# V times transposed weights as three fp32r products of split operands, with V split one sequence per step

## Chip, cores and metric

One Trainium2 chip, one core. The metric is the device time of one execution in microseconds (us), the median of three runs.

## The reference, cut to what matters

A gated block with two attention layers and two feed-forward layers on x of 8 sequences of 128 tokens by 512, fp32. The part in question is the second attention: 32 query heads in 8 groups of 4, head size 128, keys and values from a context of the same shape.

```python
qg = q.reshape(bs, N_KV_HEADS, g, s, D_K)
scores = jnp.einsum('bhgqd,bhkd->bhgqk', qg, k) / scale
masked = jnp.where(mask[:, None, None].astype(bool), scores, -1000000000.0)
w = jax.nn.softmax(masked, axis=-1)
out = jnp.einsum('bhgqk,bhkd->bhgqd', w, v)
out = out.reshape(bs, N_Q_HEADS, s, D_V).transpose(0, 2, 1, 3).reshape(bs, s, N_Q_HEADS * D_V)
return out @ wo
```

After it comes the last layer: a base linear layer (W_base, b_base) plus eight LoRA experts weighted by a sparsemax router.

## The kernel before, in words

The kernel has three stages, each a block of five instruction streams. The first makes keys and values (written to HBM), and the first attention; the second is the quantized feed-forward layer; the third, from about 348.7 us of the span, is the second attention and the last layer. The change touches the third alone.

The third stage runs 64 steps n = 8g + b over head group g (8) and sequence b (8). Two steps of a window of 16 come ahead of a loop of three windows, and the last window is written out to step 67, where the last layer is worked in. Each engine has its own function `step(k, j, last)` with n = 16k + j, and works strictly in the order written there. The engines meet by semaphores. One step spreads a sequence over three steps: scores of sequence n, transposes of the weights and the V product of n-1, output projection of n-2, and rotary queries of unit n+5 (4 sequences of one head).

fp32 operands that are to be multiplied fast are split in a high part rounded to fp32r (`_hi`, a copy by ScalarE) and the rest (`_lo`, a subtraction by VectorE), and `product3` (L164 to L168) adds three fp32r products: hi hi, hi lo, lo hi. The queries and the output projection work so. Scores (L1475) and the V product (L1488) are fp32 products, recorded as two matmuls each.

The order of a step on each engine, with lines:
- TensorE (`step`, L1499): scores (L1475, into c_s), queries (`product3`, 12 matmuls, into c_q), transposes of pn (L1482, into c_pt), projection (`product3`, 12 matmuls, into c_o), V product `weigh_v` (L1488, into c_ot). In steps 50 to 54 chunk and router transposes (L1533, L1539) follow.
- VectorE (L1355): [wb_lo, L1360, steps 51 to 54], oT_lo (L1347), mask (L1333), maximum and its negative (L1336, L1338), subtractions of weight splits (L121, L1327), reciprocal (L1343), r_cos (L149), residual (L1352), rotation (L155), in the last window layer norm statistics, base and xT_lo.
- ScalarE (L1271): [wb_hi, L1280], wq_hi and wo_hi (L117, L1252), four exponentials (L1258), two swaps (L138, L139), pT's copy `back` (L1265), oT_hi (L1269). In step 1 alone `back` comes ahead of the exponentials.
- GpSimd (POOL): pn (L1212), r_sin (L144); after step 0 the first wo_lo (L1243); in the last window the bias (L1223, L1230).
- SP issues all transfers in order: at the stage's start the router weights, next query and output weights, lora_A, lora_B and the biases (L1181 to L1185); then for each group the K and V load once the group before has begun (L96, L97), and weights.

Queries end with unit 63 in step 58. The last layer's router and LoRA weights are split in step 60 (L1305, L1383).

The V product's waits and order before:

```python
pe.wait_ge(s_pTc, m + 1)
need(pe, s_olo, m)
pe.matmul(b_ot[:, :], v_sb[:, g2, b, :], pT[:, :, :], start=True, stop=True).then_inc(s_oT, 1)
```

Of the kernel before, what the change touches and what calls it, by code (L numbers as in the profile page):

```python
# [14 lines left out]
P = 128  # L15
B = 8
# [20 lines left out]
def build(nc, x, ctx_in, mask, g_xattn, g_ffn, w_gate, w_up, w_down, wq, wk, wv, wo,  # L37
# [5 lines left out]
    with root:  # L43
# [996 lines left out]
        with ExitStack() as st:  # L1040
# [10 lines left out]
            rinv = alloc(st, "rinv", [P, R], F32)  # L1051
            pT = alloc(st, "pT", [P, R, S], F32)
            oT_hi = alloc(st, "oT_hi", [P, 2, R, S], F32R)
# [8 lines left out]
            s_sc, s_msk, s_mx0, s_mx, s_ex, s_ri, s_nrm = (sem(n) for n in ("s_sc", "s_msk", "s_mx0", "s_mx", "s_ex", "s_ri", "s_nrm"))  # L1062
            s_pT, s_pTc, s_oT, s_ohi, s_olo, s_o, s_acc = (sem(n) for n in ("s_pT", "s_pTc", "s_oT", "s_ohi", "s_olo", "s_o", "s_acc"))

# [5 lines left out]
            wr_raw = alloc(st, "wr_raw", [E, D], F32)  # L1070
            ra = alloc(st, "ra", [P, C, NRT], F32)
            ra_hi = alloc(st, "ra_hi", [P, C, NRT], F32R)
            ra_lo = alloc(st, "ra_lo", [P, C, NRT], F32R)
            lb = alloc(st, "lb", [P, D], F32)
            bias_b = alloc(st, "bias_b", [P, D], F32)
            bias_r = alloc(st, "bias_r", [P, E], F32)
# [11 lines left out]
            b_l = [b_o[0], b_o[1], b_q[0], b_s[1]]  # L1088
            s_dr, s_da, s_db, s_dbias = (sem(n) for n in ("s_dr", "s_da", "s_db", "s_dbias"))
            s_wbT, s_wbhi, s_wblo, s_rT, s_rTc, s_rahi, s_ralo = (  # L1090
# [32 lines left out]
            def splits(k, j, last):  # L1123


                b = j % 8
                more = not (last and j >= 8)
                return (8 * k + 4 * (j // 8 + 1), b - 1 if more and 1 <= b <= 4 else None,
                        b - 4 if more and b >= 4 else None, (j // 8 + 1) % 2)

            def run_steps(eng, step, after_first=None):
# [27 lines left out]
            @blk.sync  # L1159
            def _(sp):  # L1160
                def load_wo(slot, g, h):
                    sp.dma_start(wo_raw[:, slot, :], wo[bass.ds((g * R + h) * DH, DH), :]).then_inc(s_woraw[slot], 16)

                def query_weights(g, w0):

                    for h in range(R):
                        sp.wait_ge(s_wqlo, w0 - R + h + 1)
                        load_wq(sp, g, h)

                def output_weights(g, w0, h0):  # L1170

                    for h in (h0, h0 + 1):
                        need(sp, s_wolo, w0 + h - 1)
                        load_wo(h % 2, g, h)

                sp.dma_start(wr_raw[:, :], W_router).then_inc(s_dr, 16)
                query_weights(1, R)
                for h in range(2):
                    load_wo(h, 1, h)
                for e in range(E):  # L1180
                    sp.dma_start(ra[:, :, E + e * RANK:E + (e + 1) * RANK],  # L1181
                                 lora_A[e].rearrange("(c p) r -> p c r", p=P)).then_inc(s_da, 16)
                sp.dma_start(lb[:, :], lora_B.rearrange("e r o -> (e r) o")).then_inc(s_db, 16)
                sp.dma_start(bias_b[:, :], b_base.rearrange("(a n) -> a n", a=1).broadcast_to([P, D])).then_inc(s_dbias, 16)
                sp.dma_start(bias_r[:, :], b_router.rearrange("(a n) -> a n", a=1).broadcast_to([P, E])).then_inc(s_dbias, 16)  # L1185

                def window(k, last):

                    for j in range(1 if last else 2):
                        g, w = 2 * k + 1 + j, 8 * k + R * (1 + j)  # L1190
                        sp.wait_ge(s_o, 16 * k + 8 * j + 1)
                        load_kv_heads(sp, (1 + j) % 2, g)
                        if not last:
                            query_weights(g + 1, w + R)
                        output_weights(g, w, 2)
                        if not last:
                            output_weights(g + 1, w + R, 0)

                with sp.Fori(0, NWIN - 1) as k:
                    window(k, False)  # L1200
                window(NWIN - 1, True)
                for b in range(B):
                    sp.wait_ge(s_yo, b + 1)
                    sp.dma_start(out[b], x_res[:, b, :]).then_inc(s_out, 16)
                sp.wait_ge(s_out, 16 * B)

            @blk.gpsimd
            def _(pool):
# [6 lines left out]
                def step(k, j, last):  # L1215
                    n = WIN * k + j
                    if with_scores(j, last):
                        normalise(n)
                    for u, *_u in units(k, j, last):
                        sin_part(pool, u)  # L1220
                    if last and j == J_NORM:
                        pool.wait_ge(s_dbias, 32)
                        pool.tensor_tensor(bias_b[:, :], bias_b[:, :], tg[:, 3:4].broadcast_to([P, D]),  # L1223
                                           ALU.mult).then_inc(s_gbias, 1)
                        pool.wait_ge(s_gbias, 1)
                    b = batch_at(j, last, J_TRANS)
                    if b is not None:

                        pool.wait_ge(s_applied, NORMS + b + 1)
                        pool.tensor_tensor(x_res[:, b, :], x_res[:, b, :], bias_b[:, :], ALU.add).then_inc(s_xb, 1)  # L1230
                    if batch_at(j, last, J_NORM) is not None:
                        ln_root(pool)
# [16 lines left out]
            def _(act):  # L1249
# [12 lines left out]
                def back(m):  # L1262

                    act.wait_ge(s_pT, m + 1)
                    act.activation(pT[:, :, :], by_chunk(b_pt[:, :]), ACT.Copy).then_inc(s_pTc, 1)  # L1265

# [4 lines left out]
                def step(k, j, last):  # L1271
# [9 lines left out]
                    if last and j == J_ROUTER + 1:  # L1281
                        act.wait_ge(s_rT, 1)
                        act.activation(ra[:, :, 0:E], b_s[(j - 1) % 2][:, 0:C * E].rearrange("p (c e) -> p c e", c=C),
                                       ACT.Copy).then_inc(s_rTc, 1)
# [17 lines left out]
                    if last and j == J_BASE:  # L1302
                        act.wait_ge(s_rTc, 1)
                        act.wait_ge(s_da, 16 * E)
                        act.activation(ra_hi[:, :, :], ra[:, :, :], ACT.Copy).then_inc(s_rahi, 1)  # L1305
                    if b is not None:
                        act.wait_ge(s_n3T, b + 1)
                        act.activation(xT_hi[:, :, b * P:(b + 1) * P], by_chunk(b_x[:, :]), ACT.Copy).then_inc(s_n3hi, 1)
                    if with_output(j, last):
                        out_hi(n - 1, (j - 1) % 2)  # L1310

                def split_first():
# [11 lines left out]
            def _(dve):  # L1324
# [30 lines left out]
                def step(k, j, last):  # L1355
# [18 lines left out]
                    for i, (u, src, half, h, _w) in enumerate(todo):  # L1374
                        cos_part(dve, u, src)
                        if i + 1 < len(todo):
                            rotate(dve, u, half, h)
                    b, bb = batch_at(j, last, J_TRANS), batch_at(j, last, J_BASE)
                    if bb is not None and j <= WIN:
# [9 lines left out]
                    for u, src, half, h, _w in todo[-1:]:  # L1389
                        rotate(dve, u, half, h)  # L1390
                    if batch_at(j, last, J_NORM) is not None:
                        dve.wait_ge(s_acc, n - 2 + 3)
# [28 lines left out]
                def sparsemax(g):  # L1421
# [8 lines left out]
                    def over_experts(ap):  # L1430
                        return ap.unsqueeze(2).broadcast_to([P, GRP, E])

                    dve.wait_ge(s_lg, g + 1)
                    for i in range(2):
# [28 lines left out]
                dve.wait_ge(s_kvec, 1)  # L1463
                run_steps(dve, step)
                for b in range(B):
# [3 lines left out]
            def _(pe):  # L1469
# [14 lines left out]

                def weigh_v(m, g2, b):
                    pe.wait_ge(s_pTc, m + 1)
                    need(pe, s_olo, m)
                    pe.matmul(b_ot[:, :], v_sb[:, g2, b, :], pT[:, :, :], start=True, stop=True).then_inc(s_oT, 1)  # L1488

# [9 lines left out]
                def step(k, j, last):  # L1499
# [20 lines left out]
                    if last and j == WIN:  # L1520
                        weigh_v(n - 1, (j - 1) // 8 % 2, (j - 1) % 8)
                    if with_projection(j, last):
# [3 lines left out]
                    if with_output(j, last) and not (last and j == WIN):  # L1526
                        weigh_v(n - 1, (j - 1) // 8 % 2, (j - 1) % 8)
                    c = chunk_at(j, last)
# [29 lines left out]
                def base(b):  # L1558
# [3 lines left out]
                    if b == B - 2:  # L1562
                        pe.wait_ge(s_pTc, G * B)
                    else:
# [32 lines left out]
                def lora(b):  # L1597
# [3 lines left out]
                    need(pe, s_yo, b - 3)  # L1601
                    pe.matmul(b_l[b % 4][:, :], hwT[:, b % GRP, :], lb[:, :], start=True, stop=True).then_inc(s_lora, 1)  # L1602

# [40 lines left out]
```

## Time and profile before

| | |
|---|---|
| runs | 902.49, 899.82, 901.09 us; median 901.09 |
| profiled execution | span 898.6 us (first to last instruction); its own time is not given apart from it |
| busy share of the span | TensorE 87%, weight loads 66%, VectorE 71%, ScalarE 47%, GpSimd 42% |
| mean granted TensorE clock | 0.949 |
| HBM read, written | 44.59 MB, 10.49 MB |

In the profile PE is TensorE's matmuls, PEld its weight loads, DVE VectorE, ACT ScalarE, POOL GpSimd, SPq the queue of SP. L12 is line 12 of the kernel. Records of matmuls overlap, as they are pipelined: the pace is the distance between starts. A granted clock of 1.00 is 2.4 GHz, 0.50 is 1.2 GHz. In a timeline the bracket at a row's end is the engine's idle time ahead of it and what ended it; `x2` merges neighbouring instructions of one kind.

### The profile page before, as it was taken

The page shows a single profiled execution, that of the slowest core. Times are in us where ns is not written, and L with a number is a line of the kernel's source. Part 1 is how long each engine was busy: PE and PEld are TensorE (multiplying, and loading weights), DVE is VectorE, ACT ScalarE, POOL GpSimd, SP SyncE. Part 2 cuts the span into 40 slices and gives each one's busy share as a digit, 9 for nine tenths or more (in the row PEclk, how much of TensorE's full clock was granted, in tenths as well). Part 3 has the DMA queues.
Part 4 walks back from the last instruction along what each step waited for, and adds up shares of the span by engine and source line. Part 5 has one row for each costly group of instructions (what it writes and reads, how often), then busy time and mean ns, then how long its engine had stood idle before and what let it go on. Part 6 is the DMA issues. An engine that isn't in the chain of part 4 may idle for free.

```text
span 898.6 us, 12223 instructions
## 1 busy us (share of the span) xinstructions
PE 778.9 (87%) x3816; PEld 594.2 (66%) x3824; DVE 635.5 (71%) x1117; ACT 426.8 (47%) x1068; POOL 374.8 (42%) x313
## 2 busy tenths in 40 slices
PE   2678777665666887899999999999999999999998
PEld 2566655554233456677777778777777777777875
DVE  5999979994689774666666666666666666656655
ACT  2443432224334354655555655655556656555520
POOL 2467757864466563523333333222333332234320
PEclk9798999678899798999999999999999999999999
DMA  8533231212500003310310310401203101000002
GB/s 299 188 117 107 89 109 56 79 47 97 161 1 0 1 1 83 101 41 24 82 49 12 105 35 0 117 23 56 60 23 82 47 12 53 19 1 1 1 1 93
DMA packets 52234, 55.60 MB, mean 62 GB/s; under 512 B 7576, under 2 KB 33304, under 8 KB 52192
## 3 DMA queue, kind: packets, MB, share of 16 engines
q1 hardware_dynamic: 52192, 55.09, 19.6%
q8 instruction: 21, 0.34, 0.2%
q14 instruction: 21, 0.17, 0.1%
HBM read 44.59 MB, written 10.49 MB: 61 GB/s over the span
## 4 chain that ended last, share of the span: by engine, by line
PE 54%; ACT 3%; DVE 2%; POOL 1%; issue 1%; DVEq 0%; ACTq 0%; POOLq 0%
PE c_q L168 6%; PE c_q L166 6%; PE c_q L167 6%; PE c_ot L1488 6%; PE c_o L166 6%; PE c_o L167 6%; PE c_o L168 6%; PE c_s L1475 6%; PE c_pt L1482 3%; ACT pr L1258 1%; POOL wo_lo L1243 1%; DVE nmax L1336 0%; ACT pT L1265 0%; DVE oT_lo L1347 0%; PE c_o L1602 0%
## 5 line engine op out<-in xcount | busy, mean ns | idle before, releaser
L1212 POOL TENSOR_TENSOR pn<-pr,rinv 128x512 f32<-128x512 f32 x64 | 66.7, 1042 | 335.6 <-DVE rinv L1343 335.6
L1258 ACT ACTIVATE pr<-sc_m,nmax 128x128 f32<-128x128 f32 x256 | 99.7, 391 | 111.8 <-DVE nmax L1338 111.8
L166 PE MATMUL c_o<-wo_hi,oT_hi 128*128 128x512 f32 x256 | 107.8, 421 | 3.3 <-DVE oT_lo L1347 3.3
L167 PE MATMUL c_o<-wo_lo,oT_hi 128*128 128x512 f32 x256 | 101.9, 398 | 0.0
L168 PE MATMUL c_o<-wo_hi,oT_lo 128*128 128x512 f32 x256 | 101.9, 398 | 0.0
L166 PE MATMUL c_q<-xT_hi,split 128*128 128x512 f32 x240 | 99.6, 415 | 0.0
L168 PE MATMUL c_q<-xT_hi,split 128*128 128x512 f32 x240 | 94.7, 395 | 0.0
L167 PE MATMUL c_q<-xT_lo,split 128*128 128x512 f32 x240 | 94.1, 392 | 0.0
L1475 PEld LDWEIGHTS c_s<-raw 128*128 128x128 f32 x512 | 67.4, 193 | 31.4 <-issue 31.3
L144 POOL TENSOR_TENSOR r_sin<-r_swap,tab 128x512 f32<-128x512 f32 x64 | 82.4, 1287 | 9.3 <-ACT r_swap L139 8.6
L149 DVE TENSOR_TENSOR r_cos<-c_q,tab 128x512 f32<-128x512 f32 x60 | 41.5, 692 | 63.1 <-ACT r_swap L139 63.1
L1269 ACT ACTIVATE oT_hi<-c_ot 128x512 fp32r<-128x512 f32 x64 | 38.3, 599 | 86.1 <-PE c_ot L1488 86.1
L1475 PE MATMUL c_s<-raw 128*128 128x128 f32 x512 | 68.5, 277 | 3.7 <-PEq L794 3.7
L1352 DVE SCALAR_TENSOR_TENSOR x_res<-c_o,tg,x_res 128x512 f32<-128x512 f32 x64 | 48.0, 750 | 31.3 <-PE c_o L168 31.3
L1488 PE MATMUL c_ot<-pT,raw 128*128 128x512 f32 x128 | 66.1, 597 | 2.4 <-ACT pT L1265 2.4
L1020 PE MATMUL b_gu<-wguT,x_qT 128*128 128x512 bf16 (+1 forms) x185 | 45.2, 404 | 26.1 <-DVE inter L879 17.0
L1343 DVE RECIPROCAL rinv<-rsum 128x4 f32<-128x4 f32 x64 | 11.4, 178 | 76.2 <-ACT pr L1258 76.2
L166 PEld LDWEIGHTS c_o<-wo_hi,oT_hi 128*128 128x128 f32 x256 | 48.6, 190 | 13.0 <-DVE oT_lo L1347 3.8
L168 PEld LDWEIGHTS c_o<-wo_hi,oT_lo 128*128 128x128 f32 x256 | 48.6, 190 | 11.8
L167 PEld LDWEIGHTS c_o<-wo_lo,oT_hi 128*128 128x128 f32 x256 | 48.9, 191 | 9.2 <-issue 0.2
L217 ACT ACTIVATE xn<-x_res,rn 128x512 f32<-128x512 f32 x32 | 26.1, 815 | 59.9 <-POOL rn L211 48.6
L1020 PEld LDWEIGHTS b_gu<-wguT,x_qT 128*128 128x128 bf16 x192 | 19.6, 108 | 49.5 <-DVE inter L879 20.2
(258 smaller groups left out, 1939.5 us busy)
## 6 DMA issues: line engine op xcount, KB each, us to landing
raw<-in_L_xattn_wq_dram SPq DMA_DIRECT2D x32, 256.0 KB, 4.8
wo_raw<-in_L_xattn_wo_dram SPq DMA_DIRECT2D x28, 256.0 KB, 2.6
kt_scratch<-k_rot SPq DMA_DIRECT2D x16, 256.0 KB, 2.0
v_scratch<-v_out SPq DMA_DIRECT2D x16, 256.0 KB, 2.3
raw<-kt_scratch SPq DMA_DIRECT2D x8, 512.0 KB, 3.7
raw<-v_scratch SPq DMA_DIRECT2D x8, 512.0 KB, 5.1
raw<-in_L_ffn_w_down_dram SPq DMA_DIRECT2D x8, 344.0 KB, 3.9
raw<-in_L_ffn_w_gate_dram SPq DMA_DIRECT2D x10, 256.0 KB, 4.4
```

The lines of the kernel that those rows point to most:

```text
L144: pool.tensor_tensor(by_seq(r_sin[:, :]), by_seq(r_swap[:, :]), over_seqs(sin_t), ALU.mult).then_inc(s_qt2, 1)
L149: dve.tensor_tensor(by_seq(r_cos[:, :]), by_seq(src[:, :]), over_seqs(cos_t), ALU.mult).then_inc(s_qt1, 1)
L166: pe.matmul(out_ap, lhs[0], rhs[0], start=start, stop=False)
L167: pe.matmul(out_ap, lhs[0], rhs[1], start=False, stop=False)
L168: return pe.matmul(out_ap, lhs[1], rhs[0], start=False, stop=stop)
L1020: last = pe.matmul(gu[q % 2][j][:, 0:n], x_qT[:, c, :], wguT[:, j, c, o:o + n], start=(c == 0), stop=(c == C - 1))
L1212: pool.tensor_tensor(pn[:, :, :], pr[:, :, :], rinv[:, :].unsqueeze(2).broadcast_to([P, R, S]), ALU.mult).then_inc(s_nrm, 1)
L1258: last = act.activation(pr[:, h, :], sc_m[:, h, :], ACT.Exp, bias=nmax[:, 1, h:h + 1], scale=L1_SCALE, accum_out=rsum[:, h:h + 1])
L1269: act.activation(oT_hi[:, par, :, :], by_chunk(b_ot[:, :]), ACT.Copy).then_inc(s_ohi, 1)
L1352: dve.scalar_tensor_tensor(x_res[:, b, :], b_o[par][:, :], tg[:, 1:2], x_res[:, b, :], ALU.mult, ALU.add).then_inc(s_acc, 1)
L1475: last = pe.matmul(b_s[par][:, h * S:(h + 1) * S], qT[:, b // 4, h, (b % 4) * S:(b % 4 + 1) * S], kt_sb[:, g2, b * S:(b + 1) * S], start=T ...
L1488: pe.matmul(b_ot[:, :], v_sb[:, g2, b, :], pT[:, :, :], start=True, stop=True).then_inc(s_oT, 1)
```

## The change

The V product becomes `product3` of v_hi, v_lo with pT_hi, pT_lo. pT's copy gives pT_hi; VectorE makes pT_lo (`weights_lo`) behind r_cos. V is split one sequence per step, three steps ahead of scores of that sequence (`values_split`): ScalarE copies v_hi as the last instruction of its step, VectorE subtracts v_lo behind the rotation. The first five sequences are split at once: v_hi ahead of ScalarE's step 0, v_lo after VectorE's step 0. To make room, the last layer's small buffers are put over buffers of the attention, so their loads move on SP's queue from the stage's start to behind the last window's loads, with waits of their own.

```diff
-            pT = alloc(st, "pT", [P, R, S], F32)
+            pT_hi = alloc(st, "pT_hi", [P, R, S], F32R)
+            pT_lo = alloc(st, "pT_lo", [P, R, S], F32R)
+            v_hi = alloc(st, "v_hi", [P, B, DH], F32R)
+            v_lo = alloc(st, "v_lo", [P, B, DH], F32R)
+            s_vhead, s_vrest, s_pThi, s_pTlo = (sem(n) for n in ("s_vhead", "s_vrest", "s_pThi", "s_pTlo"))
...
-            ra = alloc(st, "ra", [P, C, NRT], F32)
-            ra_hi = alloc(st, "ra_hi", [P, C, NRT], F32R)
-            ra_lo = alloc(st, "ra_lo", [P, C, NRT], F32R)
-            lb = alloc(st, "lb", [P, D], F32)
-            bias_b = alloc(st, "bias_b", [P, D], F32)
+            ra = raw0[:, 2 * T:2 * T + C * NRT].rearrange("p (c n) -> p c n", c=C)
+            ra_hi = wo_hi[:, 0, 0:2, :].rearrange("p h n -> p (h n)")[:, 0:C * NRT].rearrange("p (c n) -> p c n", c=C)
+            ra_lo = wo_lo[:, 0, 0:2, :].rearrange("p h n -> p (h n)")[:, 0:C * NRT].rearrange("p (c n) -> p c n", c=C)
+            lb, bias_b = wo_raw[:, 0, :], wo_raw[:, 1, :]
...
+            V_FIRST = 5
+
+            def values_split(k, j, last):
+
+                if j < 2 or last and j - V_FIRST >= 8:
+                    return None
+                i = (j - V_FIRST) // 8 + 1
+                return WIN * k + j - V_FIRST + 8, i % 2, 2 * k + i, (j - V_FIRST) % 8
...
-                for e in range(E):
-                    sp.dma_start(ra[:, :, E + e * RANK:E + (e + 1) * RANK],
-                                 lora_A[e].rearrange("(c p) r -> p c r", p=P)).then_inc(s_da, 16)
-                sp.dma_start(lb[:, :], lora_B.rearrange("e r o -> (e r) o")).then_inc(s_db, 16)
-                sp.dma_start(bias_b[:, :], b_base.rearrange("(a n) -> a n", a=1).broadcast_to([P, D])).then_inc(s_dbias, 16)
-                sp.dma_start(bias_r[:, :], b_router.rearrange("(a n) -> a n", a=1).broadcast_to([P, E])).then_inc(s_dbias, 16)
+                sp.dma_start(bias_r[:, :], b_router.rearrange("(a n) -> a n", a=1).broadcast_to([P, E])).then_inc(s_dbr, 16)
...
+                sp.wait_ge(s_vrest, 8 * (G - 1))
+                for e in range(E):
+                    sp.dma_start(ra[:, :, E + e * RANK:E + (e + 1) * RANK],
+                                 lora_A[e].rearrange("(c p) r -> p c r", p=P)).then_inc(s_da, 16)
+                sp.wait_ge(s_wolo, HQ)
+                sp.dma_start(bias_b, b_base.rearrange("(a n) -> a n", a=1).broadcast_to([P, D])).then_inc(s_dbias, 16)
+                sp.dma_start(lb, lora_B.rearrange("e r o -> (e r) o")).then_inc(s_db, 16)
...
-                        pool.wait_ge(s_dbias, 32)
-                        pool.tensor_tensor(bias_b[:, :], bias_b[:, :], tg[:, 3:4].broadcast_to([P, D]),
+                        pool.wait_ge(s_dbias, 16)
...
-                    act.activation(pT[:, :, :], by_chunk(b_pt[:, :]), ACT.Copy).then_inc(s_pTc, 1)
+                    act.activation(pT_hi[:, :, :], by_chunk(b_pt[:, :]), ACT.Copy).then_inc(s_pThi, 1)
+
+                def v_split(k, j, last):
+                    at = values_split(k, j, last)
+                    if at is not None:
+                        q, slot, g, b = at
+                        act.wait_ge(s_kv[slot], 16 * (g - slot) + 32)
+                        act.activation(v_hi[:, b, :], v_sb[:, slot, b, :], ACT.Copy).then_inc(s_vhead, 1)
...
+                        act.wait_ge(s_vrest, 8 * (G - 1))
...
+                        act.wait_ge(s_o, WIN * (NWIN - 1) + 8)
...
+                    v_split(k, j, last)
+
+                act.wait_ge(s_kv[0], 32)
+                act.activation(v_hi[:, 0:V_FIRST, :], v_sb[:, 0, 0:V_FIRST, :], ACT.Copy).then_inc(s_vhead, V_FIRST)
...
+                def weights_lo(m):
+                    dve.wait_ge(s_pThi, m + 1)
+                    dve.tensor_tensor(pT_lo[:, :, :], by_chunk(b_pt[:, :]), pT_hi[:, :, :].bitcast(F32),
+                                      ALU.subtract).then_inc(s_pTlo, 1)
+
+                def v_first():
+                    dve.wait_ge(s_vhead, V_FIRST)
+                    dve.tensor_tensor(v_lo[:, 0:V_FIRST, :], v_sb[:, 0, 0:V_FIRST, :],
+                                      v_hi[:, 0:V_FIRST, :].bitcast(F32), ALU.subtract).then_inc(s_vrest, V_FIRST)
...
+                    if with_output(j, last):
+                        weights_lo(n - 1)
...
+                    at = values_split(k, j, last)
+                    if at is not None:
+                        q, slot, g, vb = at
+                        dve.wait_ge(s_vhead, q + 1)
+                        dve.tensor_tensor(v_lo[:, vb, :], v_sb[:, slot, vb, :], v_hi[:, vb, :].bitcast(F32),
+                                          ALU.subtract).then_inc(s_vrest, 1)
...
+                    dve.wait_ge(s_dbr, 16)
...
-                run_steps(dve, step)
+                run_steps(dve, step, v_first)
...
-                def weigh_v(m, g2, b):
-                    pe.wait_ge(s_pTc, m + 1)
+                def weigh_v(m, b):
+                    pe.wait_ge(s_pTlo, m + 1)
+                    pe.wait_ge(s_vrest, m + 1)
                     need(pe, s_olo, m)
-                    pe.matmul(b_ot[:, :], v_sb[:, g2, b, :], pT[:, :, :], start=True, stop=True).then_inc(s_oT, 1)
+                    product3(pe, b_ot[:, :], (v_hi[:, b, :], v_lo[:, b, :]), (pT_hi[:, :, :], pT_lo[:, :, :])).then_inc(s_oT, 1)
...
-                        pe.wait_ge(s_pTc, G * B)
+                        pe.wait_ge(s_pTlo, G * B)
```

## Rows read from the trace of the kernel before

**Rows 1.** Windows, stage's middle; columns window, length, engines' busy time, clock, DMA
```profile
400.00:500.00 100.00, 100.00 (x491) 79.73 (x490) 63.34 (x116) 58.42 (x168) 29.89 (x26) 1.00 0.13 38
```

**Rows 2.** Timeline of one plain step; columns start, duration, engine, line, operation
```profile
568.81 0.39 PE L168 MATMUL c_o<-wo_hi,oT_lo 128*128 128x512 f32 x1
...
569.04 1.02 PE L1488 MATMUL c_ot<-pT,raw 128*128 128x512 f32 x2
...
569.90 1.05 PE L1475 MATMUL c_s<-raw 128*128 128x128 f32 x8
...
570.10 0.60 ACT L1269 ACTIVATE oT_hi<-c_ot 128x512 fp32r<-128x512 f32 x1 [1.36 <-PE c_ot L1488]
...
570.73 0.69 DVE L1347 TENSOR_TENSOR oT_lo<-c_ot,oT_hi 128x512 fp32r<-128x512 f32 x1
...
571.33 0.68 DVE L1333 TENSOR_TENSOR sc_m<-c_s,mask_lim 128x512 f32<-128x512 f32 x1
...
572.98 0.40 ACT L1258 ACTIVATE pr<-sc_m,nmax 128x128 f32<-128x128 f32 x1 [1.24 <-DVE nmax L1338]
...
575.87 0.60 ACT L1265 ACTIVATE pT<-c_pt 128x512 f32<-128x512 f32 x1
...
575.88 0.69 DVE L149 TENSOR_TENSOR r_cos<-c_q,tab 128x512 f32<-128x512 f32 x1 [1.04 <-ACT r_swap L139]
...
576.78 1.02 PE L1488 MATMUL c_ot<-pT,raw 128*128 128x512 f32 x2
```

**Rows 3.** Timeline of a step of the last window with a W_base chunk
```profile
755.78 1.12 PE L1488 MATMUL c_ot<-pT,raw 128*128 128x512 f32 x2 [0.24 <-ACT pT L1265]
...
756.94 0.60 ACT L1269 ACTIVATE oT_hi<-c_ot 128x512 fp32r<-128x512 f32 x1 [1.22 <-PE c_ot L1488]
...
757.44 0.59 ACT L1280 ACTIVATE split<-c_s 128x512 fp32r<-128x512 f32 x1
...
758.06 0.69 DVE L1360 TENSOR_TENSOR split<-c_s,split 128x512 fp32r<-128x512 f32 x1 [0.81 <-ACT split L1280]
...
758.67 0.68 DVE L1347 TENSOR_TENSOR oT_lo<-c_ot,oT_hi 128x512 fp32r<-128x512 f32 x1
...
763.81 0.60 ACT L1265 ACTIVATE pT<-c_pt 128x512 f32<-128x512 f32 x1
...
764.46 1.13 PE L1488 MATMUL c_ot<-pT,raw 128*128 128x512 f32 x2 [0.20 <-ACT pT L1265]
```

**Rows 4.** Groups of instructions by form; busy time, mean ns, idle before
```profile
L1258 ACT ACTIVATE pr<-sc_m,nmax 128x128 f32<-128x128 f32 x256 | 99.7, 391 | 111.8 <-DVE nmax L1338 111.8
...
L1458 DVE TENSOR_TENSOR sc_m<-c_s,z 128x128 f32<-128x128 f32 x4 | 0.9, 284 | 0.0
```

**Rows 5.** Timeline: stage's start, and starts of single V products
```profile
360.34 1.69 DVE L155 TENSOR_TENSOR raw<-r_cos,r_sin 128x512 f32<-128x512 f32 x1 [0.75 <-POOL r_sin L144]
...
362.38 1.13 PE L1488 MATMUL c_ot<-pT,raw 128*128 128x512 f32 x2 [0.69 <-ACT pT L1265]
...
375.27 1.13 PE L1488 MATMUL c_ot<-pT,raw 128*128 128x512 f32 x2 [0.51 <-ACT pT L1265]
...
747.21 1.02 PE L1488 MATMUL c_ot<-pT,raw 128*128 128x512 f32 x2
...
829.14 1.02 PE L1488 MATMUL c_ot<-pT,raw 128*128 128x512 f32 x2
...
837.33 1.02 PE L1488 MATMUL c_ot<-pT,raw 128*128 128x512 f32 x2
```

**Rows 6.** Transfers: SP issuing the V load, and the bias issue (KB, landing)
```profile
375.50 0.39 SPq L97 DMA_DIRECT2D raw<-v_scratch  x1
...
bias_b<-in_L_ffn_b_base_dram SPq DMA_DIRECT2D x1, 256.0 KB, 3.1
```

**Rows 7.** Windows of an earlier stage, and behind TensorE's idle stretch
```profile
241.00:255.00 14.00, 7.62 (x58) 4.49 (x58) 11.00 (x24) 5.20 (x10) 8.16 (x8) 1.00 0.00 0
...
370.80:373.80 3.00, 3.00 (x8) 2.34 (x7) 1.58 (x4) 2.05 (x9) 0.04 (x1) 0.50 0.00 0
```

More of the change, by code:

```diff
@@ L1062, in build @@
             s_sc, s_msk, s_mx0, s_mx, s_ex, s_ri, s_nrm = (sem(n) for n in ("s_sc", "s_msk", "s_mx0", "s_mx", "s_ex", "s_ri", "s_nrm"))
-            s_pT, s_pTc, s_oT, s_ohi, s_olo, s_o, s_acc = (sem(n) for n in ("s_pT", "s_pTc", "s_oT", "s_ohi", "s_olo", "s_o", "s_acc"))
+            s_pT, s_oT, s_ohi, s_olo, s_o, s_acc = (sem(n) for n in ("s_pT", "s_oT", "s_ohi", "s_olo", "s_o", "s_acc"))
             ER = E * RANK
@@ L1088, in build @@
             b_l = [b_o[0], b_o[1], b_q[0], b_s[1]]
-            s_dr, s_da, s_db, s_dbias = (sem(n) for n in ("s_dr", "s_da", "s_db", "s_dbias"))
+            s_dr, s_da, s_db, s_dbias, s_dbr = (sem(n) for n in ("s_dr", "s_da", "s_db", "s_dbias", "s_dbr"))
             s_wbT, s_wbhi, s_wblo, s_rT, s_rTc, s_rahi, s_ralo = (
@@ L1221, in step @@
                     if last and j == J_NORM:
-                        pool.wait_ge(s_dbias, 32)
-                        pool.tensor_tensor(bias_b[:, :], bias_b[:, :], tg[:, 3:4].broadcast_to([P, D]),
+                        pool.wait_ge(s_dbias, 16)
+                        pool.tensor_tensor(bias_b, bias_b, tg[:, 3:4].broadcast_to([P, D]),
                                            ALU.mult).then_inc(s_gbias, 1)
@@ L1229, in step @@
                         pool.wait_ge(s_applied, NORMS + b + 1)
-                        pool.tensor_tensor(x_res[:, b, :], x_res[:, b, :], bias_b[:, :], ALU.add).then_inc(s_xb, 1)
+                        pool.tensor_tensor(x_res[:, b, :], x_res[:, b, :], bias_b, ALU.add).then_inc(s_xb, 1)
                     if batch_at(j, last, J_NORM) is not None:
@@ L1520, in step @@
                     if last and j == WIN:
-                        weigh_v(n - 1, (j - 1) // 8 % 2, (j - 1) % 8)
+                        weigh_v(n - 1, (j - 1) % 8)
                     if with_projection(j, last):
@@ L1526, in step @@
                     if with_output(j, last) and not (last and j == WIN):
-                        weigh_v(n - 1, (j - 1) // 8 % 2, (j - 1) % 8)
+                        weigh_v(n - 1, (j - 1) % 8)
                     c = chunk_at(j, last)
@@ L1601, in lora @@
                     need(pe, s_yo, b - 3)
-                    pe.matmul(b_l[b % 4][:, :], hwT[:, b % GRP, :], lb[:, :], start=True, stop=True).then_inc(s_lora, 1)
+                    pe.matmul(b_l[b % 4][:, :], hwT[:, b % GRP, :], lb, start=True, stop=True).then_inc(s_lora, 1)
                 run_steps(pe, step)
```

## The prediction

> **What bounds the kernel now.** I read the stages first (busy time by windows), then one step of the last attention stage in order of time, then the few steps in which TensorE waited, then prices and transfers. The stage runs 64 steps, one for each head group and sequence. Over the middle 100 us TensorE is busy 100.00 us at a granted clock of 1.00, VectorE 63 us and ScalarE 58 us [rows 1], so it looks like a TensorE stage. The order of time shows a second limit close behind. A V product (L1488) starts at 569.04, the next at 576.78: a step is 7.74 us. Between them runs a closed chain through other engines, closed because each engine works in order: V product, oT_hi on ScalarE (570.10), oT_lo on VectorE (570.73), then behind it in VectorE's queue the mask (571.33), maximum, ScalarE's exponentials (572.98), two swaps, and pT's copy (575.87, 0.60 long), which the next V product waits for. It ends at 576.47, and a release takes 0.05, so this chain is 7.48 us long and has only 0.26 us of slack [rows 2].
>
> Where the chain is longer it already sets the pace. In four steps of the last window a chunk of W_base is split, and the step becomes 8.68 us (755.78 to 764.46), with TensorE idle before the product until pT [rows 3]. There the pair wb_hi (757.44), wb_lo (758.06) stands between oT_hi (756.94) and oT_lo (758.67): 1.73 us instead of the 0.63 of the plain step [rows 2, 3]. So a pair of this kind on ScalarE and VectorE costs 1.10 us of chain, and 8.68 - 1.10 = 7.58 is the plain chain when TensorE has to wait (0.10 more than above, since the product then starts from an idle engine: oT_hi comes 1.16 instead of 1.06 us after it).
>
> **The change, part by part.**
> *The product.* The fp32 product with the hop to the scores takes 0.86 us (569.04 to 569.90), two matmuls 0.43 apart. An fp32r product follows the one before by 0.23 (568.81 to 569.04) [rows 2]. Three are 0.69: 0.17 less on TensorE, and on the chain too: the last starts at 0.46 and takes 0.39, against 0.43 and 0.59, so -0.17, of which I take 0.16. TensorE's work per step falls to 7.57 us.
>
> *pT_lo.* The product now waits for a subtraction on VectorE (new weights_lo) behind pT's copy. In its queue it stands after r_cos (L149), which starts with the copy (575.88); VectorE's next instruction could follow 0.6 later, just as the copy ends. So pT_lo starts 0.63 after the copy's start, takes 0.69 as oT_lo does with the same shape and source, and 0.05 to the release: 1.37 from copy to product against 0.65 [rows 2, 3]. That is +0.72 on the chain. Behind it are queued the residual and the rotation; they are done 1.3 us after the product starts and VectorE then waits anyway.
>
> *V split, one sequence per step.* ScalarE copies v_hi (128x128) behind oT_hi, VectorE subtracts v_lo at its step's end, and out_lo of the next step stands behind it. Its operands are needed only four steps later, but the place in both queues puts it between oT_hi and oT_lo: the same place as the wb pair, with a quarter of the columns. v_hi starts 0.50 after oT_hi. Its price isn't in this trace: a quarter of the 0.59 of wb_hi would be 0.15, the 128-wide exponential takes 0.39 [rows 3, 4]. I take 0.31, nearer the row of its width. v_lo: a 128-wide subtraction or product took 0.28 [rows 4], and VectorE starts the next instruction about 0.08 before one ends (0.61 for a 0.69) [rows 3]: 0.21. Sum 0.50 + 0.34 + 0.21 = 1.05 against 0.63: +0.42 (0.26 to 0.55).
> The Trainium skill ("VectorE: DVE Perf Modes", section on the TRN2 errata) holds that operations that read SBUF pay a fixed cost per instruction and advises tiles of 512 elements or more. It speaks against splitting V in pieces of 128; by its formulas, an estimate, v_hi is 0.293 and v_lo 0.291 us, which would take about 1 us from my total.
>
> *New step.* 7.58 - 0.16 + 0.72 + 0.42 = 8.56 us, against 7.57 of TensorE work: the chain binds, TensorE idles about 0.9 us before each V product. That is 0.81 more than 7.75.
>
> *How many steps.* From 375.27 (second V product) to 747.21 (fiftieth) are 48 steps of 7.75 [rows 5]: +0.81 each, 38.9 us. The four steps with the wb pair: 8.68 - 0.16 + 0.72, and v_hi goes ahead of wb_hi on ScalarE, +0.21, while v_lo fits before wb_lo: 9.45, +0.78 each, 3.1 us. The four plain ones after: three at +0.81, one that the router's transposes had made longer at +0.2: 2.6. The last six (before V products 59 to 64, where layer norm and the base product take over from the queries): three of about 8.2, as between 829.14 and 837.33 [rows 5], are TensorE's own work, and VectorE's queue just keeps up: nil. The one without swaps (59), the one in which the router weights are split (61) and the last (64), whose product stood right behind pT, take the subtraction in full: 0.9, 0.9 and 0.65. Together 2.4.
>
> *The stage's start.* The first V product came early (362.38), as pT's copy goes ahead of the exponentials there [rows 5]. pT_lo does not: it stands behind step 1's mask, maximum and r_cos. Ahead of that VectorE now also splits V's first five sequences at once, 640 wide, 0.85 by proportion to 0.69 for 512, up to 1.9 if it meets GpSimd's wo_lo as the rotation at 360.34 did (1.69 instead of 0.69) [rows 2, 5]; I take 1.3. Mask(1) at 363.3, pT_lo 5.2 later, V product at 369.2. TensorE idles 7 us and falls to its lower level, 1.2 GHz, as after the idle stretch ahead of 370.8, where fp32r products came at half the pace [rows 7]. The second V product then starts near 379.5, not 375.27: +4.2 (2.4 at full clock, 6 if the low level lasts). v_hi's 640-wide copy is hidden: ScalarE waits there for the scores.
>
> *Transfers moved.* lora_A (8), lora_B and the bias leave the head of SP's queue, where the K and V load of the next group was issued only at 375.50, after a wait for TensorE, so nothing there moves up. They now stand behind the last window's loads: lora_A after v_lo 56 (step 52, used in step 60), bias and lora_B after wo_lo 32 (step 55, used in step 58; landing takes 3.1 us) [rows 6]. SP has only the outputs left behind them. v_hi's new wait for V's landing comes three steps after the issue. Nil; the shortest cover is the two steps (17 us) that POOL, which would wait for the bias, leaves it.
>
> *Sum.* 38.9 + 3.1 + 2.6 + 2.4 + 4.2 = 51.2. Against the profiled span of 898.6: 949.8. The median of the runs, 901.09, stands 2.5 above the span: 952.3.
>
> **Rivals.**
> *A. The chain binds as above:* 952. For it: rows 3 show the chain binding already once it exceeds TensorE's work. Its own bounds: v_hi and v_lo from 0.26 to 0.55 over 58 steps (-9 to +7), the start (-2 to +2): 940 to 962.
> *B. TensorE stays the bound and the change pays:* 64 products x 0.17 = 10.9 saved: 890. It needs both additions to fit in 0.26 us of slack; the point from which it decides is a chain under 7.57. Against it: pT_lo alone is 0.72. The Trainium skill ("Perfetto Trace Analysis", Identifying the Most-Contended Engine) says to optimize the engine with the highest occupancy first; by that rule the change should give these 11 us, as TensorE is at 100% in rows 1.
> *C. Only pT_lo is on the chain,* the V pair hiding in waits: 8.14 a step, +0.39 x 58 = 23, with 4 at the start and 3 at the end: 931. Against it: VectorE's oT_lo is queued behind v_lo.
> *D. The clock falls with the new 0.9 us gaps:* at 1.2 GHz every other stretch, TensorE's 7.57 becomes over 10 us a step: above 1,040. Against it: a stretch of 14 us with TensorE busy 7.62 kept 1.00 [rows 7].
> *E. The change doesn't do what it says* (products at another pace than 0.23): no sign, the same form runs beside it in every step.
>
> **How the numbers follow.** A 0.83, C 0.07, B 0.05, D 0.03, little steps hidden or lost in balance (no change) 0.02. The time is A's. The range takes A's bounds and reaches down to C: 930 to 964. About 0.3% is what a measurement of this kernel can tell from no change. Faster is B, 0.05; same 0.02; slower A, C and D, 0.93.
>
> **What would show it.** Right: V products 8.5 to 8.6 apart; TensorE idle before each, ended by pT_lo on VectorE; busy share about 0.9 in the middle with clock 1.00; v_lo released by v_hi, and oT_lo 1.05 after oT_hi's start; first two V products near 369 and 379.5. Wrong: steps of 7.6 with no idle (B), steps of 8.1 with oT_lo 0.63 after oT_hi (C), a clock below 1.00 in the middle (D), or a GpSimd wait for the bias.

## The result and the profile after

The kernel with the change takes 953.74 us (median of 4 runs, 953.48 to 956.8) against 900.46 (median of 4, 898.34 to 902.49) before on the same chip: a ratio of 1.0602, 95% interval 1.0579 to 1.0624. The forecast was 952.3. The profiled executions have spans of 951.7 (in 953.6 us) and 898.6 us, at mean granted clocks of 0.947 and 0.949.

The page of the kernel after, the first line of its part 1 and of its part 4 (the chain that ended last, by engine, as shares of the span). Before, 54% of the span was TensorE's part of that chain and 3% ScalarE's.

```profile
PE 782.6 (82%) x3880; PEld 601.4 (63%) x3888; DVE 684.2 (72%) x1241; ACT 439.1 (46%) x1128; POOL 373.9 (39%) x313
...
DVE 25%; ACT 20%; PE 11%; issue 7%; ACTq 0%; POOL 0%; DVEq 0%; POOLq 0%
```

Busy time by windows of the kernel after (columns: window; its length, then busy us and instructions of PE, PEld, DVE, ACT, POOL; granted clock; DMA share; GB/s). It answers to [rows 1], where PE was 100.00:

```profile
400.00:500.00 100.00, 91.62 (x455) 73.03 (x454) 65.74 (x128) 55.20 (x164) 27.48 (x24) 1.00 0.14 40
```

TensorE's records leave 8.4 us of 100 free, no engine is full, and the clock stays 1.00: a chain that passes from engine to engine sets the pace. The timeline of one plain step of the kernel after (start, duration, engine, line, operation; in brackets the idle time before and its releaser) answers to [rows 2]:

```profile
568.58 0.50 PE L166 MATMUL c_ot<-pT_hi,v_hi 128*128 128x512 f32 x1 [0.69 <-DVE pT_lo L1374]
...
568.92 0.39 PE L167 MATMUL c_ot<-pT_lo,v_hi 128*128 128x512 f32 x1
...
569.15 0.40 PE L168 MATMUL c_ot<-pT_hi,v_lo 128*128 128x512 f32 x1
...
569.59 0.60 ACT L1290 ACTIVATE oT_hi<-c_ot 128x512 fp32r<-128x512 f32 x1 [1.78 <-PE c_ot L168]
570.08 0.30 ACT L1286 ACTIVATE v_hi<-raw 128x128 fp32r<-128x128 f32 x1
...
570.42 0.29 DVE L1434 TENSOR_TENSOR v_lo<-raw,v_hi 128x128 fp32r<-128x128 f32 x1 [0.63 <-ACT v_hi L1286]
...
570.62 0.68 DVE L1384 TENSOR_TENSOR oT_lo<-c_ot,oT_hi 128x512 fp32r<-128x512 f32 x1
...
571.23 0.68 DVE L1360 TENSOR_TENSOR sc_m<-c_s,mask_lim 128x512 f32<-128x512 f32 x1
...
572.87 0.40 ACT L1272 ACTIVATE pr<-sc_m,nmax 128x128 f32<-128x128 f32 x1 [1.96 <-DVE nmax L1365]
...
575.77 0.60 ACT L1279 ACTIVATE pT_hi<-c_pt 128x512 fp32r<-128x512 f32 x1
575.77 0.69 DVE L149 TENSOR_TENSOR r_cos<-c_q,tab 128x512 f32<-128x512 f32 x1 [1.05 <-ACT r_swap L139]
...
576.40 0.69 DVE L1374 TENSOR_TENSOR pT_lo<-c_pt,pT_hi 128x512 fp32r<-128x512 f32 x1
...
577.14 0.50 PE L166 MATMUL c_ot<-pT_hi,v_hi 128*128 128x512 f32 x1 [0.70 <-DVE pT_lo L1374]
```

The products are 8.56 us apart. Walk the loop: product to oT_hi 1.01; oT_hi to oT_lo 1.03, with v_hi and v_lo between them (0.63 in [rows 2]); oT_lo to pT_hi 5.15, where [rows 2] have 5.14 from oT_lo to pT; pT_hi to the next product 1.37, with pT_lo between. 1.01 + 1.03 + 5.15 + 1.37 = 8.56. The middle of the loop hasn't changed; both additions stand at its joints.

The stage's start, timeline of the kernel after:

```profile
361.59 0.60 ACT L1279 ACTIVATE pT_hi<-c_pt 128x512 fp32r<-128x512 f32 x1
361.81 1.88 DVE L1379 TENSOR_TENSOR v_lo<-raw,v_hi 128x640 fp32r<-128x640 f32 x1
...
363.61 0.68 DVE L1360 TENSOR_TENSOR sc_m<-c_s,mask_lim 128x512 f32<-128x512 f32 x1
...
365.05 1.01 DVE L1365 TENSOR_SCALAR nmax<-nmax 128x4 f32<-128x4 f32 x1
...
369.61 0.68 DVE L1374 TENSOR_TENSOR pT_lo<-c_pt,pT_hi 128x512 fp32r<-128x512 f32 x1
...
370.34 0.80 PE L166 MATMUL c_ot<-pT_hi,v_hi 128*128 128x512 f32 x1 [8.79 <-DVE pT_lo L1374]
...
379.89 0.50 PE L166 MATMUL c_ot<-pT_hi,v_hi 128*128 128x512 f32 x1
```

pT_hi was ready at 362.2, and its subtraction stood behind the split of five sequences and step 1's mask, maximum and r_cos.

Where the 53.1 us between the spans arose, by the starts of the V products in both traces:

| part | before | after | more | forecast |
|---|---|---|---|---|
| start to V product 2 | 375.27 | 379.89 | 4.6 | 4.2 |
| 48 steps | 371.94 | 411.61 | 39.7 | 38.9 |
| four with the wb pair | 34.6 | 37.7 | 3.1 | 3.1 |
| four plain steps | 31.6 | 34.2 | 2.6 | 2.6 |
| last six | 45.1 | 48.4 | 3.3 | 2.4 |
| V product 64 to the end | 40.0 | 39.9 | -0.1 | 0 |

### The profile page after: what moved, and what is told of

Same layout as the page of the kernel before. It is cut to its first block, busy times and chain, and to the rows that moved or that the text cites. A ratio compares the mean times of both kernels' runs of the same rounds, so it can differ in the third digit from the quotient of the medians.

```text
span 951.7 us, 12547 instructions
## 1 busy us (share of the span) xinstructions
PE 782.6 (82%) x3880; PEld 601.4 (63%) x3888; DVE 684.2 (72%) x1241; ACT 439.1 (46%) x1128; POOL 373.9 (39%) x313
## 4 chain that ended last, share of the span: by engine, by line
DVE 25%; ACT 20%; PE 11%; issue 7%; ACTq 0%; POOL 0%; DVEq 0%; POOLq 0%
ACT pr L1272 9%; DVE nmax L1363 5%; DVE r_cos L149 4%; DVE oT_lo L1384 4%; DVE sc_m L1360 4%; DVE pT_lo L1374 4%; ACT r_swap L139 4%; ACT r_swap L138 4%; PE c_ot L166 3%; ACT v_hi L1286 2%; PE c_ot L168 2%; PE c_ot L167 2%; DVE nmax L1365 1%; ACT oT_hi L1290 1%; DVE stats L196 1%
## 5 line engine op out<-in xcount | busy, mean ns | idle before, releaser
L166 PE MATMUL c_ot<-pT_hi,v_hi 128*128 128x512 f32 x64 | 31.8, 497 | 51.6 <-DVE pT_lo L1374 51.5
L1020 PE MATMUL b_gu<-wguT,x_qT 128*128 128x512 bf16 (+1 forms) x185 | 45.1, 403 | 26.2 <-DVE inter L879 17.2
L166 PEld LDWEIGHTS c_ot<-pT_hi,v_hi 128*128 128x128 f32 x64 | 12.0, 188 | 77.5 <-DVE pT_lo L1374 77.1
```

The lines of the kernel that those rows point to most:

```text
L166: pe.matmul(out_ap, lhs[0], rhs[0], start=start, stop=False)
L1020: last = pe.matmul(gu[q % 2][j][:, 0:n], x_qT[:, c, :], wguT[:, j, c, o:o + n], start=(c == 0), stop=(c == C - 1))
```

## The experiments

The theory of the prediction: a closed chain of 7.58 us ran beside TensorE's 7.75, and pT_lo and the V pair lengthen it. Its rivals: TensorE stays the bound (B), only pT_lo counts (C). Ratios are against the kernel before on the same chip. "Step" is the distance of V products in the middle; the last stage's first scores came anywhere from 346.4 to 352.0 in these profiled executions (352.0 with the V pair alone), with nothing changed ahead of them, so steps say more than totals.

### The V pair alone

```diff
+                        act.activation(v_hi[:, b % 2, :], v_sb[:, slot, b, :], ACT.Copy).then_inc(s_vhead, 1)
+                        dve.tensor_tensor(v_lo[:, vb % 2, :], v_sb[:, slot, vb, :], v_hi[:, vb % 2, :].bitcast(F32),
+                                          ALU.subtract).then_inc(s_vrest, 1)
```

Added to the kernel before, in the change's places. The results go unused and the product stays fp32. Of the small buffers only lora_B's and the bias's move as in the change.

> The V product stays one fp32 product from the unsplit V; v_hi and v_lo are made for each sequence in the places where the change makes them, and nobody uses them. Theory (the pair stands between oT_hi and oT_lo on the chain): oT_lo starts 1.03 to 1.05 us after oT_hi in place of 0.63, a plain step is 7.98 to 8.00 us, and the time is about 15 us above the kernel before, 915. Rival (the pair fills time in which ScalarE and VectorE wait anyway, only pT_lo costs): 7.75 a step, 900.

Measured: 917.43 us, 1.0172 (1.0133 to 1.0212), step 7.99. Timeline of this kernel:

```profile
602.55 1.13 PE L1514 MATMUL c_ot<-pT,raw 128*128 128x512 f32 x2
...
603.72 0.60 ACT L1287 ACTIVATE oT_hi<-c_ot 128x512 fp32r<-128x512 f32 x1 [1.22 <-PE c_ot L1514]
...
604.21 0.30 ACT L1283 ACTIVATE v_hi<-raw 128x128 fp32r<-128x128 f32 x1
...
604.55 0.29 DVE L1414 TENSOR_TENSOR v_lo<-raw,v_hi 128x128 fp32r<-128x128 f32 x1 [0.51 <-ACT v_hi L1283]
...
604.76 0.68 DVE L1366 TENSOR_TENSOR oT_lo<-c_ot,oT_hi 128x512 fp32r<-128x512 f32 x1
```

oT_lo starts 1.04 after oT_hi: the pair costs the chain 0.41, of which the step shows 0.24, since 0.17 of slack (7.75 - 7.58) goes first. C is out.

The busy share doesn't show this. By windows, this kernel (columns as above):

```profile
400.00:500.00 100.00, 100.00 (x477) 76.00 (x476) 64.48 (x123) 59.34 (x175) 29.79 (x26) 1.00 0.15 40
```

TensorE reads 100.00 as in [rows 1], yet the step is 0.24 longer: its records overlap, and so cover a short wait. What tells whether TensorE is the bound is the pace, and whether it moves when the chain is made shorter.

### pT_lo alone

```diff
+                    dve.tensor_tensor(pT_lo[:, :, :], by_chunk(b_pt[:, :]), pT[:, :, :],
+                                      ALU.subtract).then_inc(s_pTlo, 1)
-                    pe.wait_ge(s_pTc, m + 1)
+                    pe.wait_ge(s_pTlo, m + 1)
```

The kernel before with the subtraction and the wait for it. The fp32 product still reads pT, and the subtraction's result goes unused; small buffers as in the experiment above.

> The V product stays one fp32 product of unsplit operands, but it waits for a subtraction of pT's shape on VectorE in the place of pT_lo, whose result nobody uses. Theory: 7.58 + 0.72 = 8.30 us a plain step, about 9.40 in the four steps with a W_base chunk, and about 3 us at the stage's start: 937. Rival (the V pair is what costs, pT_lo is hidden behind r_cos): 7.75 a step, 900 to 903.

Measured: 938.29 us, 1.0421 (1.0376 to 1.0465), step 8.32, the first V product at 368.46 after 6.98 us of idle TensorE. Timeline of this kernel:

```profile
601.79 0.60 ACT L1267 ACTIVATE pT<-c_pt 128x512 f32<-128x512 f32 x1
...
602.42 0.69 DVE L1349 TENSOR_TENSOR pT_lo<-c_pt,pT 128x512 f32<-128x512 f32 x1
...
603.16 1.12 PE L1498 MATMUL c_ot<-pT,raw 128*128 128x512 f32 x2 [0.29 <-DVE pT_lo L1349]
```

1.37 from copy to product, as in the kernel after. pT_lo costs 0.74 of chain and, less 0.17 of slack, 0.57 of step: it is the dearer half, and most of the start's loss too. The two parts add 0.24 + 0.57 = 0.81 to the step, and the whole change 0.81 too (8.56 - 7.75). That they agree is partly chance: each part alone used up the slack (0.17 once too often), and the whole change has the cheaper product (0.16).

### The V pair moved off the joint

```diff
+                    v_split(k, j, last)
...
                     for u, src, *_u in units(k, j, last):
                         swap(act, u, src)
...
-                    v_split(k, j, last)
```

Of the kernel after, v_hi moves from the end of ScalarE's step to just ahead of the exponentials (behind wo's split), and v_lo from the end of VectorE's step to just ahead of the reciprocal. The same instructions run.

> The changed kernel with the V pair moved: v_hi behind the weight splits, ahead of the exponentials on ScalarE, v_lo behind the mask, the maximum and the weight splits on VectorE, where both wait. Theory: oT_lo again 0.63 after oT_hi, a plain step of 8.15 us, 930. Rival (what costs is the amount of work on VectorE and ScalarE, wherever it stands): 8.56 a step, 953.

Measured: 931.24 us, 1.0337 (1.0303 to 1.0371), step 8.15. Timeline of this kernel:

```profile
602.70 0.60 ACT L1290 ACTIVATE oT_hi<-c_ot 128x512 fp32r<-128x512 f32 x1 [1.78 <-PE c_ot L168]
...
603.33 0.69 DVE L1384 TENSOR_TENSOR oT_lo<-c_ot,oT_hi 128x512 fp32r<-128x512 f32 x1 [0.43 <-ACT oT_hi L1290]
...
603.72 0.30 ACT L1286 ACTIVATE v_hi<-raw 128x128 fp32r<-128x128 f32 x1
...
606.05 0.28 DVE L1412 TENSOR_TENSOR v_lo<-raw,v_hi 128x128 fp32r<-128x128 f32 x1
```

oT_lo is 0.63 behind oT_hi again, the step 0.41 shorter, with not one instruction less. Both halves of the pair run where their engines waited.

### The order around pT turned round

```diff
+                    if with_output(j, last) and not early:
+                        back(n - 1)
                     for u, src, *_u in units(k, j, last):
                         swap(act, u, src)
-                    if with_output(j, last) and not early:
-                        back(n - 1)
```

pT_hi's copy goes ahead of the two swaps on ScalarE, and pT_lo ahead of r_cos on VectorE. Three kernels have this order: the one above with it; the kernel after with it (V pair left in place); and, as a control, the kernel before with the copy ahead of the swaps.

> As the one before, and pT's copy ahead of the two swaps on ScalarE, pT_lo ahead of r_cos on VectorE. Theory: the chain loses the two swaps (1.22 us) and falls below TensorE's own work, so the product's saving shows: 7.57 us a plain step, TensorE 100% busy in the middle, about 896 with 4 us still lost at the stage's start. Rival (VectorE's queue becomes the bound, as r_cos, residual and rotation now come late and oT_lo stands behind them): 7.8 to 8.0 a step, 905 to 918.

> The changed kernel with pT's copy ahead of the swaps and pT_lo ahead of r_cos, and the V pair left where the change has it. Theory: the swaps leave the chain, but v_lo stands behind the late rotation and ahead of oT_lo, so a step is 7.87 us (7.66 of e4 plus 0.21) and the time 911. Rival (the V pair still costs its full 0.42): 8.08 a step, 923. Other rival (nothing of it left, TensorE is the bound): 7.6, 897.

> The kernel before with pT's copy ahead of the swaps and nothing else: whether the order alone is worth something without the fp32r product. Theory: TensorE is the bound there, 7.75 a step stays, only the four steps with a W_base chunk fall from 8.68 to TensorE's 8.16: 899. Rival (the order is what makes e4 quick, not the product): 7.6 a step, 892.

Measured: 899.79 us (0.9996, 0.9979 to 1.0012), step 7.59 for twelve steps and 7.66 then; 915.18 (1.0166, 1.0137 to 1.0194), step 7.87; 898.21 (0.998, 0.9964 to 0.9996), step 7.75. With both moves the whole loss is gone. The kernel before gains 0.2% from the order, in its four steps with the wb pair (8.19 instead of 8.67): its plain step stays 7.75 on a shorter chain, so 7.75 is TensorE's own pace. The expectation of 911 for the second was missed by 4. Of that 2.2 lie in the steps before V products 59 to 61, which took 10.08, 8.76 and 9.50 us (9.11, 8.13 and 8.91 in the first kernel); for the rest no cause is shown. The first kernel missed its 896 by 4, mostly as it took steps of 7.66 where 7.57 was expected; these come from another chain. Timeline of the first of the three:

```profile
560.31 0.47 PE L166 MATMUL c_ot<-pT_hi,v_hi 128*128 128x512 f32 x1
...
560.80 1.28 POOL L144 TENSOR_TENSOR r_sin<-r_swap,tab 128x512 f32<-128x512 f32 x1 [0.45 <-ACT r_swap L139]
...
561.27 0.60 ACT L1290 ACTIVATE oT_hi<-c_ot 128x512 fp32r<-128x512 f32 x1 [0.55 <-PE c_ot L168]
...
562.18 0.69 DVE L155 TENSOR_TENSOR raw<-r_cos,r_sin 128x512 f32<-128x512 f32 x1
...
562.79 0.68 DVE L1384 TENSOR_TENSOR oT_lo<-c_ot,oT_hi 128x512 fp32r<-128x512 f32 x1
```

The swaps now end later, so GpSimd's r_sin ends at 562.08, the rotation waits for it, and oT_lo, queued behind the rotation, starts 1.52 after oT_hi.

### The rotation deferred, and the tail

```diff
+                    if j >= 2:
+                        for u, _s, half, h, _w in units(k, j - 1, last):
+                            rotate(dve, u, half, h)
...
-                    if last and j == J_BASE:
+                    if last and j == WIN:
```

The first kernel of the three, with each step's last rotation done one step later, behind the maximum, and the two edits of the start shown further down (the first split of five sequences ahead of step 0, the first pT_lo ahead of step 1's mask). Then that kernel with ra_lo moved (second edit) from the step before V product 61 to the last one (`j == WIN`), and the last V product behind the projection.

> e4 with three more moves on VectorE: the rotation of a unit goes to the next step behind the maximum, V's first split goes ahead of step 0, and the first pT_lo ahead of step 1's mask. Theory (in e4 GpSimd's r_sin, the rotation and oT_lo make a second chain of 7.66, and the start loses 4 us): 7.59 in all plain steps, first two V products near 363 and 376, 893 to 894. Rival (the rotation wasn't what held e4): 7.66 a step, 897.

> e7, and in the last window ra_lo goes from step 60 to step 64, where VectorE has little to do, and the last V product goes behind the projection as in the other steps. Theory: the steps before V products 61 and 64 lose 0.8 and 0.5 us: 1.3 us less than e7, 892. Rival (the last layer's own order sets the end, and the saving is waited away there): the same as e7.

Measured: 890.12 us (0.9891, 0.9868 to 0.9913), step 7.59 to 7.60; and 887.41 (0.9873, 0.9851 to 0.9895). Both are 3 to 5 us quicker than expected; in the first the second V product came at 374.15 (376 expected). Busy time by windows of the first:

```profile
400.00:500.00 100.00, 100.00 (x514) 83.78 (x513) 76.02 (x145) 60.23 (x184) 30.36 (x26) 1.00 0.16 46
```

Now the cheaper product pays: 7.75 - 7.59 = 0.16 a step, and 8.1 us less than the control above, the fp32 product with a chain short enough. That TensorE is the bound again follows from the pace, 7.59 against about 7.57 of its own work, not from the 100.00. The control lacks this kernel's other moves; that they would give the fp32 product nothing in a plain step is argued from its 7.75, not tried. The second kernel has the lowest time of all and beats both kernels of this study. Of its 2.7 us over the first, 2.1 are seen in the traces from the first V product to the end, where 1.3 were expected: 1.1 in the steps before V products 61 to 63 (ra_lo gone from there), 1.0 from V product 63 to the end. Its two edits weren't tried apart, and the intervals of the two kernels overlap.

### V split four sequences at a time

```diff
-            V_FIRST = 5
+            V_FIRST = 8
-                        act.activation(v_hi[:, b, :], v_sb[:, slot, b, :], ACT.Copy).then_inc(s_vhead, 1)
+                        act.activation(v_hi[:, b:b + 4, :], v_sb[:, slot, b:b + 4, :], ACT.Copy).then_inc(s_vhead, 4)
```

The kernel after with the pair in every fourth step, 512 wide (v_lo likewise), and eight sequences at the start.

> The changed kernel with V split four sequences at a time, in every fourth step (512 columns, the first eight at once), in the same places of both queues. Theory: a pair of 512 costs 1.10 us of chain as the W_base pair does and a step without it nothing, so three steps of 8.14 to 8.16 and one of 9.25: 8.42 on average against 8.56, about 7 us less over the stage, 1 or 2 more at its start: 947 to 949. Rival (in the free steps something else takes the pair's place and the wide pair is only a loss): 954 or more.

Measured: 946.99 us, 1.0495 (1.0463 to 1.0527); three steps of 8.16, one of 9.34. Timeline of this kernel, the fourth step:

```profile
576.34 0.62 ACT L1286 ACTIVATE v_hi<-raw 128x512 fp32r<-128x512 f32 x1
...
577.07 0.69 DVE L1434 TENSOR_TENSOR v_lo<-raw,v_hi 128x512 fp32r<-128x512 f32 x1 [1.01 <-ACT v_hi L1286]
```

A pair 512 wide takes 1.31 of busy time, one 128 wide 0.59: per sequence 0.33 against 0.59. On the chain it is (9.34 - 8.16) / 4 = 0.30 a sequence against 0.41, a mean step of 8.46. So more than half of a narrow instruction doesn't depend on its width. The Trainium skill ("VectorE: DVE Perf Modes", section on the TRN2 errata) has such a fixed cost per instruction, and the estimate of 0.291 by its formula for v_lo agrees with the 0.29 measured. But width gave 0.10 a step where place gave 0.41.

### The start alone

```diff
+                    if early:
+                        weights_lo(n - 1)
-                run_steps(dve, step, v_first)
+                v_first()
+                run_steps(dve, step)
```

The kernel after with only the two edits of the start.

> The changed kernel with V's first split ahead of VectorE's step 0 and the first pT_lo ahead of step 1's mask, all else as it is. Theory (of the 4.6 us lost at the start all hang on these two places): first V product near 363, second near 375 to 376, plain steps still 8.56, 949 to 950. Rival (the start is slow because the chain through the second step is longer): second V product near 379, 953.

Measured: 950.41 us, 1.0539 (1.051 to 1.0568), step 8.56. Timeline of this kernel:

```profile
350.32 0.83 DVE L1379 TENSOR_TENSOR v_lo<-raw,v_hi 128x640 fp32r<-128x640 f32 x1 [1.22 <-ACT v_hi L1337]
...
363.04 0.69 DVE L1374 TENSOR_TENSOR pT_lo<-c_pt,pT_hi 128x512 fp32r<-128x512 f32 x1 [0.33 <-ACT pT_hi L1279]
...
363.79 0.50 PE L166 MATMUL c_ot<-pT_hi,v_hi 128*128 128x512 f32 x1 [1.41 <-DVE pT_lo L1374]
```

The first V product is 6.55 earlier, but the second came at 377.98, only 1.9 earlier (2.8 against each trace's own first scores), where the theory had 375 to 376 and the rival 379. So the late subtraction was not the whole loss. Against the kernel before, each from its own first scores, 2.0 are left, and the trace divides them: 1.0 is the later mask of step 1, which now stands behind the first pT_lo (13.08 before, 14.08 here), 0.2 the scaling of its maximum (1.03 before, 1.27 here), 0.8 the second product's own pT_lo (copy to product 0.65 before, 1.44 here).

## Why the prediction was right, point by point

- *The bound and its slack.* Right: 0.17 to 0.26 us of slack, less than either addition. The first two experiments show each part binding by itself.
- *The product, -0.16.* Right: on the chain the way from product to oT_hi went from 1.16 [rows 3] to 1.01, and where TensorE is the bound a step falls by 0.16.
- *pT_lo, +0.72.* From copy to product 1.37 against 0.65, as forecast; 0.74 by its own experiment.
- *The V pair, +0.42.* 0.41, by adding it and by moving it away. v_hi took 0.30 (0.31 taken), v_lo 0.29 with 0.20 to oT_lo's start (0.21 taken).
- *48 steps, 38.9.* 39.7: a plain step is 8.54 to 8.57 as forecast, but two of the 48, where the loop jumps back, took 9.05 and 9.00. That is 0.9 us the sum lacked.
- *"TensorE idles about 0.9 us."* Mis-sized: 0.70 in the rows, and the forecast's own difference, 8.56 - 7.57, is 0.99. A product that starts after a wait has its second matmul 0.34 behind the first instead of 0.23, and the work before the wait ends with its last matmul's full 0.39. The step wasn't touched by this.
- *The start, +4.2.* 4.6. Two terms were mis-sized. The first split, taken as 1.3, took 1.88, near the bound of 1.9, beside GpSimd; the mask came 0.3 later than forecast. From the mask to pT_lo it took 6.0 (363.61 to 369.61), not 5.2. That 5.2 is a plain step's; the kernel before already took longer in step 1, where its scaling of the maximum lasted 1.03 instead of 0.17 (first rows below). TensorE idled 8.79 before the first product, not 7. It fell to the lower clock as forecast: granted clock 0.50 from 370.3 to 373.3, the product's last two matmuls 0.43 apart (370.93 and 371.36), and 0.23 apart again in the second product (380.23 and 380.46).
- *The last six, 2.4.* 3.3, the largest miss in proportion. V product 61 lost 1.3 (0.9 forecast): ra_lo took 1.38, where it took 0.85 in the kernel before. It overlaps GpSimd's bias addition in both, but before, ra_lo started first and the addition was the longer one (1.76 instead of 1.29); after, pT_lo ahead of it lets the addition start first (rows below; with the V pair alone ra_lo kept its 0.85, with pT_lo alone it took 1.39). V product 64 lost 1.14 (0.65 forecast). From the transposes ahead of it to the product 1.29 became 2.06, which is the wait that the forecast counted. The other 0.37 it missed: xT_lo stands behind pT_lo in VectorE's queue and starts 0.36 after V product 63, where it started 1.24 ahead of it before, and TensorE's base products, which stand before the transposes, waited for it.
- *Transfers.* Right, nil: no wait for the bias on GpSimd, and the tail is 0.1 shorter.

Timeline of the kernel before: mask and scaling of step 1, then ra_lo and GpSimd's bias addition.

```profile
361.96 0.68 DVE L1333 TENSOR_TENSOR sc_m<-c_s,mask_lim 128x512 f32<-128x512 f32 x1
...
363.39 1.03 DVE L1338 TENSOR_SCALAR nmax<-nmax 128x4 f32<-128x4 f32 x1
...
828.75 0.85 DVE L1383 TENSOR_TENSOR ra_lo<-ra,ra_hi 128x544 fp32r<-128x544 f32 x1 [0.20 <-ACT ra_hi L1305]
...
828.98 1.76 POOL L1230 TENSOR_TENSOR x_res<-x_res,bias_b 128x512 f32<-128x512 f32 x1
```

The same bias addition and ra_lo (its buffer lies over wo_lo, the bias's over wo_raw, and the trace names them so), timeline of the kernel after:

```profile
879.98 1.29 POOL L1244 TENSOR_TENSOR x_res<-x_res,wo_raw 128x512 f32<-128x512 f32 x1
...
880.47 1.38 DVE L1422 TENSOR_TENSOR wo_lo<-raw,wo_hi 128x544 fp32r<-128x544 f32 x1
```

Rival B named a real gain, but its condition, a chain under TensorE's work, holds only with the chain shortened. So the Trainium skill's advice to optimize the most-contended engine first ("Perfetto Trace Analysis", Identifying the Most-Contended Engine) points at TensorE, 100.00 in [rows 1]. (The page judges TensorE's headroom by the share of its peak arithmetic and by its weight loads, not by its busy matmuls; the loads are at 79.73 there, still above every other engine.) Taking work off it cost 6% in the change's order, and gave 8.1 us of 898 in an order that kept the chain off the path. Rival D fell: 0.70 us of idle a step left the clock at 1.00.

## What to carry to other kernels

Before work is moved from a full engine to emptier ones, measure the second chain: here its 0.17 to 0.26 us of slack in a step decided, not the third of its time that VectorE stood idle. What an added instruction cost was set by its place in its engine's queue: the same 0.59 us of work cost 0.41 a step between oT_hi and oT_lo, and nothing where the engines waited. Gain from a cheaper product shows only once nothing longer than TensorE's work is left, so reorder first and then judge the product. And read the bound from the distance between steps: TensorE's busy share said 100.00 at steps of 7.75, 7.99, 7.66 and 7.59 us alike.

## What the runs showed that I had not expected

- Where the loop jumps back, the chain of the kernel after is about 0.45 us longer. Timeline of the kernel after, in the step of 9.05:

```profile
510.59 0.69 DVE L1384 TENSOR_TENSOR oT_lo<-c_ot,oT_hi 128x512 fp32r<-128x512 f32 x1 [0.26 <-issue]
...
512.92 0.40 ACT L1272 ACTIVATE pr<-sc_m,nmax 128x128 f32<-128x128 f32 x1 [2.39 <-DVE nmax L1365]
...
517.26 0.50 PE L166 MATMUL c_ot<-pT_hi,v_hi 128*128 128x512 f32 x1 [1.18 <-DVE pT_lo L1374]
```

VectorE idles 0.26 ahead of oT_lo with nothing to wait for. With the V pair alone the two steps took 8.42 and 8.36 instead of 7.99. With pT_lo alone, with the V pair moved and with the wide pair they were only 0.13 to 0.15 longer than steps of their kind. So most of it came only with the narrow pair at its joint; in the plain step with the pair moved VectorE waits 0.43 ahead of oT_lo anyway, which could hide the 0.26, but no run separates this. In the kernel before, TensorE's own work hid it.
- The same subtraction, 640 wide, took 1.88 us beside a GpSimd operation and 0.83 without one (the start alone). The scaling of the maximum, 4 elements wide, took 1.01 in step 1 beside GpSimd's wo_lo, and 0.17 in step 2; in the kernel before these are 1.03 and 0.17. For ra_lo and the bias addition the rows above show whichever started second as the longer one. The first pair is shown by moving the split; the other rows are only read from what lies beside them in time.
